# Graph layer with two layer norms: who waits for whom at a PSUM bank of the dense stage

## Chip, core and metric

The kernel runs on one core of one Trainium2 chip. The metric is the device time of one execution in microseconds (us). The kernel before took 872.72 us (median of three runs, 870.72 to 872.73).

## What is computed

A message-passing layer over 100,000 nodes with 48 features and 25,000 edges, in float32, cut to what matters here:

```
gate = silu(edge_attr @ W1.T + b1) @ W2.T + b2 + adapt_logit
msg  = gate * h[dst] * (cw * mj)[:, None]
agg  = segment_sum(msg, src) / clip(segment_sum(mj, src), 1e-8)[:, None]
x1   = h + agg
l    = (x1 - mean(x1)) / sqrt(var(x1) + 1e-5) * gamma + beta
out  = layernorm(h + l)
```

The first three lines run over edges; the last three run over nodes, and each node's 48 features are normalised twice.

## The kernel before

**Sparse stage** (to about 645 us). 49 chunks of 512 edges pass through all engines: gathers of node rows, a small network on the edge attributes, messages, and scatters with addition into the DRAM tensor `sums` (50 floats a node: message sum, weight, and a projected sum). Meanwhile x is loaded into the SBUF tensor `xc` and centred. Nothing in it is touched by the change.

**Dense stage** (from about 645 us). The nodes lie as 128 partitions by 782 columns of 48 features. They are worked through in 46 tiles of 17 columns (`CJ` = 17, `NST` = 46), numbered 0 to 45. The work on one tile is spread over seven turns: in turn n, every engine does its own step for the tiles n, n-1, ... n-6, in an order written out by hand in each engine's `turn_t(n, f, on)`, where `on(lag)` says whether tile n - lag exists. `turns` writes out ten turns, loops over 24 and writes out the rest. f is a number known when the program is built, from which buffer numbers come.

What one tile goes through:

- SyncE (SP queue) fetches its part of `sums` and, at the end, stores the output (L374, L379).
- VectorE, turn n: sum of the squares (L884, both norms at once, tiles n-2 and n-5), product of tile n with the inverse weight into `y_t` (L893, which needs TensorE to be done with tile n-4), reciprocal of the standard deviations (L912), the **output rows of tile n-5 that fall to VectorE** (L927, semaphore `s_op`), its part of the product with gamma (L941), a column of means (L949). Every second turn it also prepares two tiles' inverse weights (L838, L848, L856, L867).
- GpSimd, turn n: y + x for tile n-1 (L475), product with gamma for tile n-3 (L479), scaling by the first norm for tile n-2 (L484, needs L912).
- TensorE, turn n: the **z tile** n-4, in PSUM. It is built by adding four products for each of the two parts of `SPLIT`, columns 0 to 9 and 10 to 16: beta (L1062, bf16), x (L1063), the mean term (L1067) and y (L1072), the last three with float32 operands. The two parts lie in two PSUM banks of 512 floats each (`row_z`). There are `ZRING` = 3 z tiles in PSUM.
- ScalarE, turn n: the **output columns of tile n-6 that fall to ScalarE** (`scaled`, L580, one instruction for each column, semaphore `s_o`), square root (L596), squares of z tile n-4 (L601, needs L1072) and of y (L606).

The output of a tile is z times one reciprocal for each node. `outs(f)` tells how many columns ScalarE does: `OC` = 12 of 17, for tile 44 8, for tile 45 none. VectorE does the rest, so of a usual tile ScalarE reads all of bank 0 and columns 10 and 11 of bank 1, and VectorE reads columns 12 to 16 of bank 1. Two waits keep this in order. ScalarE's copies of a tile begin when VectorE's rows of the same tile are done:

```
act.wait_ge(s_op, n - 5)
if f < NST + 5:
    scaled(f - 6, (f - 1) % 2, 0, outs(f - 6)).then_inc(s_o, 1)
```

TensorE begins a z tile when both engines are done with the tile three before it:

```
if f - 4 >= ZRING:
    pe.wait_ge(s_o, k - (ZRING - 1))
    pe.wait_ge(s_op, k - (ZRING - 1))
    pe.sem_inc(s_pe, 1)
```

That tile is n-7 in turn n, and ScalarE's copies of it are in turn n-1.

Of the kernel before, what the change touches and what calls it, by code (L numbers as in the profile page):

```python
# [58 lines left out]
CA = 10  # L59
XP = 9  # L60
TRING = 4
NST = XJ // CJ
# [20 lines left out]
ZRING = 3  # L83
# [5 lines left out]
def gnn_resnorm(nc, x, table, src_row, dst_col, src_col, weight, attr, z_rows, z_before, w1, b1, w2, emb_t, adapt_t,  # L89
# [3 lines left out]
    with ctx:  # L93
# [3 lines left out]
        def sem(name):  # L97
            return ctx.enter_context(nc.semaphore(name))
# [180 lines left out]
                             "s_z", "s_o", "s_op"))  # L279
        s_gam, s_vd = sem("s_gam"), sem("s_vd")  # L280
        s_vr, s_vx = sem("s_vr"), sem("s_vx")

        block = ctx.enter_context(nc.Block())

        def nth(c, first, ring, each):

            if isinstance(c, int):
                return (c // ring + 1) * each

            return (c - first % ring) * (each // ring) + each  # L290

        def row_z(q, a, b):

            n = int(a >= CA)
            return p_z[q][:, n, (a - n * CA) * H:(b - n * CA) * H].rearrange("p (j k) -> p j k", k=H)

        def outs(f):

            return OC_END[f - NST] if f >= NST - 2 else OC
# [191 lines left out]
        def _(act):  # L491
# [84 lines left out]
            def scaled(f, h, a, b):  # L576

                q = f % TRING
                for j in range(a, b):
                    last = nc.scalar.activation(z_t[q][:, j, :], row_z(f % ZRING, j, j + 1)[:, 0, :], ACT.Copy,  # L580
                                                scale=rs[h][:, CJ + j, :])
                return last

            def turn_t(n, f, on):
                if on(6):
                    act.wait_ge(s_rs, n - 2)
                    act.wait_ge(s_out[(f - 6) % TRING], nth(n - 6, f - 6, TRING, 16))
                    act.wait_ge(s_op, n - 5)
                    if f < NST + 5:
                        scaled(f - 6, (f - 1) % 2, 0, outs(f - 6)).then_inc(s_o, 1)  # L590
                if on(2) or on(5):
                    a, b = 0 if on(2) else CJ, 2 * CJ if on(5) else CJ
                    act.wait_ge(s_ss, n - 1)
                    if f >= 3:
                        act.wait_ge(s_rs, n - 2)
                    nc.scalar.activation(sd[:, a:b, :], ss[:, a:b, :], ACT.Sqrt, scale=1.0 / H, bias=eps[:, :]).then_inc(s_sd, 1)  # L596
                if on(4):
                    k, q = n - 4, (f - 4) % TRING
                    act.wait_ge(s_z, k + 1)
                    for a, b in SPLIT:  # L600
                        last = nc.scalar.activation(sq[:, CJ + a:CJ + b, :], row_z((f - 4) % ZRING, a, b), ACT.Square)  # L601
                    last.then_inc(s_q2, 1)
                if on(1):
                    k, q = n - 1, (f - 1) % TRING
                    act.wait_ge(s_y, k + 1)
                    nc.scalar.activation(sq[:, 0:CJ, :], y_t[q], ACT.Square).then_inc(s_q1, 1)  # L606
# [348 lines left out]
        @block.tensor  # L955
        def _(pe):
            mm = nc.tensor.matmul
            pe.wait_ge(s_w, 16 * LOADS)

            mm(p_hid[0:G, 0:NZ], adps[:, :], embs[:, :], start=True, stop=True).then_inc(s_vt, 1)  # L960
            pe.wait_ge(s_set, SET_VTS)
            mm(p_pair[0:NZ, 0:NZ], vts[:, :], embs[:, :], start=True, stop=True).then_inc(s_pair0, 1)
            pe.wait_ge(s_set, SET_TOTAL)
            pe.wait_ge(s_cst, 10)

            def spread(c, f):

                pe.wait_ge(s_zb, c + 1)
                if f >= 1:
                    pe.wait_ge(s_apart, c)  # L970
                for t in range(C):
                    last = mm(p_type[:, t * P:(t + 1) * P], zb[:, t:t + 1].broadcast_to([P, P]), ident[:, :],  # L972
                              start=True, stop=True)
                last.then_inc(s_bc, 1)

            def layer1(c, f):

                pe.wait_ge(s_row[f % RING], nth(c, f, RING, 32))
                if f >= 1:
                    pe.wait_ge(s_si, c)  # L980
                pe.sem_inc(s_pe, 1)
                mm(p_hid[0:A * H, 0:B * P], w1s, att[f % RING], start=True, stop=True).then_inc(s_g1, 1)

            def pairs(c, f):

                pe.wait_ge(s_oh, c + 1)
                if f >= 1:
                    pe.wait_ge(s_ad, c)
                for t in range(C):
                    for n in range(3):  # L990
                        last = mm(p_pair[:, t * NZ:(t + 1) * NZ], onehot[0:NZ, t * P:(t + 1) * P], pair[n],  # L991
                                  start=(n == 0), stop=(n == 2))
                last.then_inc(s_aa, 1)

            def layer2(c, f):

                pe.wait_ge(s_si, c + 1)
                if f >= 1:
                    pe.wait_ge(s_gp, c)
                for b in range(B):  # L1000
                    last = mm(p_gate[:, b * A * H:(b + 1) * A * H], hid[:, b * P:(b + 1) * P], w2s,  # L1001
                              start=True, stop=True)
                last.then_inc(s_g2, 1)

            def lookup(c, f):

                pe.wait_ge(s_ab, c + 1)
                for g in range(2):
                    if f >= 1:
                        pe.wait_ge(s_found, 2 * c - (1 - g))  # L1010
                    for b in range(2):
                        t = 2 * g + b
                        for k in range(ZK):
                            last = mm(p_look[g][:, b * ZW:(b + 1) * ZW], above[f % 2][:, k, t * P:(t + 1) * P],  # L1014
                                      zdiff[:, k, :], start=(k == 0), stop=(k == ZK - 1))
                    last.then_inc(s_look, 1)

            def group(c, f):

                pe.wait_ge(s_msg, c + 1)  # L1020
                if f >= 1:
                    pe.wait_ge(s_ev, c)
                mk = mask[f % 2]
                for k in range(C):
                    for t in range(k, C):
                        o = (t * (t + 1) // 2 + k) * P
                        last = mm(p_agg[:, k * S:(k + 1) * S], mk[:, o:o + P], rhs[:, t, :], start=(t == k), stop=(t == C - 1))  # L1027
                last.then_inc(s_ag, 1)

            def turn(c, f, more=True):  # L1030
                if more:
                    spread(c + 1, f + 1)
                    layer1(c + 1, f + 1)
                if f >= 1:
                    group(c - 1, f - 1)
                if more:
                    pairs(c + 1, f + 1)
                    layer2(c + 1, f + 1)
                    lookup(c + 1, f + 1)

            spread(0, 0)
            layer1(0, 0)
            pairs(0, 0)
            layer2(0, 0)
            lookup(0, 0)
            for c in range(NCH - 1):
                turn(c, c)
            turn(NCH - 1, NCH - 1, more=False)
            group(NCH - 1, NCH - 1)

            def turn_t(n, f, on):
                if not on(4):
                    return
                k, q, w = n - 4, (f - 4) % TRING, (f - 4) % ZRING
                if f - 4 >= ZRING:
                    pe.wait_ge(s_o, k - (ZRING - 1))
                    pe.wait_ge(s_op, k - (ZRING - 1))
                    pe.sem_inc(s_pe, 1)  # L1060
                for a, b in SPLIT:
                    mm(row_z(w, a, b), ones[:, :], bet_k[:, :, :].broadcast_to([BK, b - a, H]), start=True, stop=False)  # L1062
                    mm(row_z(w, a, b), identf[:, :], xc[:, bass.ds(k * CJ + a, b - a), :], start=False, stop=False)  # L1063
                pe.wait_ge(s_vs, k + 1)
                pe.sem_inc(s_pe, 1)
                for a, b in SPLIT:
                    mm(row_z(w, a, b), mean_w[:, :], vsum[q][:, a:b, :].broadcast_to([P, b - a, H]), start=False, stop=False)  # L1067
                pe.wait_ge(s_v, k + 1)
                pe.wait_ge(s_vd, k + 1)
                pe.sem_inc(s_pe, 1)  # L1070
                for a, b in SPLIT:
                    last = mm(row_z(w, a, b), identf[:, :], y_t[q][:, a:b, :], start=False, stop=True)  # L1072
                last.then_inc(s_z, 1)

            turns(pe, turn_t)
# [59 lines left out]
```

## Time and profile before

| | |
|---|---|
| median of three runs | 872.72 us |
| profiled execution, its own time | 874.54 us |
| its span | 872.4 us |
| busy share of the span: TensorE matmul, weight load | 74%, 58% |
| VectorE, ScalarE, GpSimd | 81%, 55%, 82% |
| mean granted clock of TensorE | 0.743 of full speed |

The profile describes one execution. Its span begins and ends with the recorded instructions, and the execution's own time is 2.1 us longer. Busy shares are means over both stages, so they say little on either. An instruction is named by its line in the program; "<-" behind an idle time names what ended it, and "issue" an idle time in which the engine waited for nothing that the profile shows. PEld is TensorE's weight load, which runs beside its matmuls; ends of matmuls are modelled. Merged rows of the timeline give the start of the first of the instructions, the time to the end of the last, and their number behind an x.

### The profile page before, as it was taken

The numbers are of one execution on the slowest core, as the hardware profiler recorded it, in microseconds if no ns is written. First come the engines' busy times: TensorE is split into PE (matmuls) and PEld (weight loads), VectorE is DVE, ScalarE is ACT, GpSimd is POOL, SyncE is SP. The second block draws the span as 40 slices with busy tenths as digits, with TensorE's granted clock in tenths as the row PEclk, the third lists the DMA queues.
The fourth block names the chain that finished last, engine by engine and source line by source line (L and its number), as shares of the span: only waits on it lengthen the run. The fifth ranks groups of instructions, "written<-read, shape, count | busy, mean of one in ns | idle before, by whom it ended". The sixth has DMA issues, their size and how long they took to land.

```text
span 872.4 us, 13894 instructions
## 1 busy us (share of the span) xinstructions
PE 646.7 (74%) x3490; PEld 501.7 (58%) x3490; DVE 709.5 (81%) x2424; ACT 477.1 (55%) x1316; POOL 713.9 (82%) x544
## 2 busy tenths in 40 slices
PE   0576786686866757668778587578519999999996
PEld 0466676675755757667677476567404555555553
DVE  5583999898989889889888587568847999999995
ACT  0545555444444454445445243244116999999996
POOL 7778888888888888888888878877659999999993
PEclk9975766767667686776655555555758999999999
DMA  7997444445444444454443434342253555555532
GB/s 238 405 409 202 92 92 83 81 86 87 87 87 86 76 68 82 86 88 87 87 86 55 83 51 87 51 69 15 11 154 121 185 184 190 177 194 178 196 116 114
DMA packets 76103, 107.44 MB, mean 123 GB/s; under 512 B 36978, under 2 KB 55938, under 8 KB 74242
## 3 DMA queue, kind: packets, MB, share of 16 engines
q1 hardware_dynamic: 40416, 95.55, 32.8%
q0 software_dynamic: 34496, 10.06, 15.6%
q10 hardware_dynamic: 1122, 1.04, 0.4%
q8 instruction: 27, 0.44, 0.2%
q14 instruction: 42, 0.34, 0.1%
HBM read 62.32 MB, written 44.29 MB: 122 GB/s over the span
## 4 chain that ended last, share of the span: by engine, by line
POOL 33%; PE 25%; DMA 17%; issue 13%; DVE 9%; ACT 1%; ACTq 0%; SPq 0%; POOLq 0%; DVEq 0%
POOL sums L457 25%; DMA sums<-arena 11%; POOL arena L443 8%; PE ps L1072 7%; PE ps L1063 7%; PE ps L1067 7%; DMA arena<-in_attr 3%; PE ps L1062 2%; DVE arena L717 2%; DVE ps L700 1%; DVE ps L761 1%; DMA bet<-in_beta 1%; DMA arena<-in_table,arena 1%; DVE ps L778 1%; DMA arena<-sums 1%
## 5 line engine op out<-in xcount | busy, mean ns | idle before, releaser
L457 POOL DMA_INDIRECT sums<-arena x196 | 309.8, 1580 | 69.7 <-issue 58.2
L443 POOL DMA_INDIRECT arena<-in_table,arena x196 | 194.7, 994 | 59.8 <-issue 50.3
L1014 PE MATMUL ps<-arena 128*128 128x196 bf16 x784 | 131.7, 358 | 59.0 <-ACT arena L515 58.9
L1027 PEld LDWEIGHTS ps<-arena 128*128 128x128 f32 x980 | 161.6, 252 | 14.6 <-DVE arena L807 6.4
L1027 PE MATMUL ps<-arena 128*128 128x50 f32 x980 | 155.3, 329 | 6.1 <-DVE arena L807 6.1
L1014 PEld LDWEIGHTS ps<-arena 128*128 128x128 bf16 x784 | 109.7, 144 | 72.8 <-ACT arena L515 65.2
L515 ACT ACTIVATE arena<-arena 128x512 bf16<-128x512 int32 x196 | 130.0, 716 | 27.9 <-DMA arena<-in_attr 14.8
L580 ACT ACTIVATE arena<-ps,rs 128x48 f32<-128x48 f32 x536 | 107.8, 334 | 7.2 <-DVE arena L927 6.0
L522 ACT ACTIVATE arena<-ps,arena 128x512 bf16<-128x512 f32 x49 | 33.6, 686 | 141.3 <-PE ps L972 141.3
L542 ACT ACTIVATE arena<-ps,arena 128x48 f32<-128x48 f32 x196 | 60.6, 389 | 90.3 <-issue 82.2
L717 DVE SCALAR_TENSOR_TENSOR arena<-arena 128x128 f32<-128x128 int32 x196 | 99.7, 546 | 0.0
L475 POOL TENSOR_TENSOR arena<-arena,xc 128x816 f32<-128x816 f32 x46 | 88.0, 1913 | 6.7 <-DVE arena L893 6.7
L1067 PE MATMUL ps<-arena,mean_w 128*128 128x480 f32 (+1 forms) x184 | 72.0, 514 | 21.9 <-DVE arena L949 21.9
L884 DVE TENSOR_REDUCE ss<-arena 128x34 f32<-128x1632 f32 (+1 forms) x49 | 85.3, 1740 | 2.4 <-ACT arena L601 1.8
L700 DVE SCALAR_TENSOR_TENSOR ps<-arena,ps 128x196 f32<-128x196 bf16 x196 | 74.5, 422 | 14.9 <-PE ps L1014 14.5
L1063 PE MATMUL ps<-xc,identf 128*128 (+2 forms) x184 | 80.6, 524 | 0.0
L484 POOL TENSOR_TENSOR arena<-arena,rs 128x816 f32<-128x816 f32 x46 | 71.6, 1557 | 8.1 <-DVE rs L912 6.8
L1072 PE MATMUL ps<-arena,identf 128*128 128x480 f32 (+1 forms) x184 | 72.1, 515 | 1.0 <-POOL arena L479 1.0
L991 PE MATMUL ps<-arena 119*128 119x119 bf16 x588 | 55.7, 267 | 19.2 <-DVE ps L761 16.9
L1001 PE MATMUL ps<-arena 97*128 97x96 f32 x196 | 47.5, 387 | 28.8 <-ACT arena L542 28.4
L1067 PEld LDWEIGHTS ps<-arena,mean_w 128*128 128x128 f32 x184 | 35.2, 192 | 51.5 <-issue 43.0
L991 PEld LDWEIGHTS ps<-arena 119*128 119x128 bf16 x588 | 49.9, 131 | 23.1 <-issue 18.2
(115 smaller groups left out, 1114.4 us busy)
## 6 DMA issues: line engine op xcount, KB each, us to landing
sums<-xc SPq DMA_DIRECT2D x14, 1400.0 KB, 23.8
out<-arena SPq DMA_DIRECT2D x45, 408.0 KB, 2.4
xc<-in_x SPq DMA_DIRECT2D x44, 408.0 KB, 4.5
arena<-in_src_row SPq DMA_DIRECT2D x49, 256.0 KB, 3.3
arena<-sums SPq DMA_DIRECT2D x45, 225.0 KB, 2.6
arena<-sums SPq DMA_DIRECT2D x45, 200.0 KB, 2.4
arena<-in_attr SPq DMA_DIRECT2D x49, 80.0 KB, 4.0
arena<-in_table,arena POOLq DMA_INDIRECT x196, 4.2
```

The lines of the kernel that those rows point to most:

```text
L443: pool.indirect_dma_start(tg[r][:, t, :], None, table, bass.IndirectOffsetOnAxis(ap=cols[:, g:g + 1], axis=0)).then_inc(s_tg[r], 16)
L457: pool.indirect_dma_start(sums, bass.IndirectOffsetOnAxis(ap=idx[r][:, t:t + 1], axis=0), agg[q][:, t, :], None, compute_op=ALU.add).then_ ...
L475: nc.gpsimd.tensor_tensor(y_t[q], y_t[q], xc[:, bass.ds(k * CJ, CJ), :], ALU.add).then_inc(s_y, 1)
L515: last = nc.scalar.activation(above[f % 2][:, k, :], row[f % RING], ACT.Sign, bias=edge[:, k:k + 1])
L580: last = nc.scalar.activation(z_t[q][:, j, :], row_z(f % ZRING, j, j + 1)[:, 0, :], ACT.Copy, scale=rs[h][:, CJ + j, :])
L717: last = V.scalar_tensor_tensor(mask[q][:, o:o + (t + 1) * P], row[r][:, 0:(t + 1) * P], srcf[:, bass.ds(c * C + t, 1)], tri[:, (C - 1 - t ...
L991: last = mm(p_pair[:, t * NZ:(t + 1) * NZ], onehot[0:NZ, t * P:(t + 1) * P], pair[n], start=(n == 0), stop=(n == 2))
L1014: last = mm(p_look[g][:, b * ZW:(b + 1) * ZW], above[f % 2][:, k, t * P:(t + 1) * P], zdiff[:, k, :], start=(k == 0), stop=(k == ZK - 1))
L1027: last = mm(p_agg[:, k * S:(k + 1) * S], mk[:, o:o + P], rhs[:, t, :], start=(t == k), stop=(t == C - 1))
L1063: mm(row_z(w, a, b), identf[:, :], xc[:, bass.ds(k * CJ + a, b - a), :], start=False, stop=False)
L1067: mm(row_z(w, a, b), mean_w[:, :], vsum[q][:, a:b, :].broadcast_to([P, b - a, H]), start=False, stop=False)
L1072: last = mm(row_z(w, a, b), identf[:, :], y_t[q][:, a:b, :], start=False, stop=True)
```

## The change

ScalarE's copies of a tile are cut in two. Columns 0 to 9, all in bank 0, no longer wait for VectorE's rows and count a new semaphore, `s_oa`, when done. Columns 10 and 11, in bank 1, wait for VectorE's rows and count `s_o` as before. TensorE's first two matmuls of a z tile, on bank 0, wait for `s_oa` alone; its next two, on bank 1, wait for `s_o` and `s_op`. Tiles 44 and 45, of which ScalarE does 8 columns and none, are handled as before. The added lines shift line numbers: L580 becomes L581, L596 L600, L601 L605, L606 L610, L1062 L1068, L1063 L1069, L1067 L1073, L1072 L1078.

```diff
--- before.py
+++ after.py
@@ -279,6 +279,7 @@
                              "s_z", "s_o", "s_op"))
         s_gam, s_vd = sem("s_gam"), sem("s_vd")
         s_vr, s_vx = sem("s_vr"), sem("s_vx")
+        s_oa = sem("s_oa")
 
         block = ctx.enter_context(nc.Block())
 
@@ -585,9 +586,12 @@
                 if on(6):
                     act.wait_ge(s_rs, n - 2)
                     act.wait_ge(s_out[(f - 6) % TRING], nth(n - 6, f - 6, TRING, 16))
+                    o = outs(f - 6)
+                    if o > CA:
+                        scaled(f - 6, (f - 1) % 2, 0, CA).then_inc(s_oa, 1)
                     act.wait_ge(s_op, n - 5)
-                    if f < NST + 5:
-                        scaled(f - 6, (f - 1) % 2, 0, outs(f - 6)).then_inc(s_o, 1)
+                    if o:
+                        scaled(f - 6, (f - 1) % 2, CA if o > CA else 0, o).then_inc(s_o, 1)
                 if on(2) or on(5):
                     a, b = 0 if on(2) else CJ, 2 * CJ if on(5) else CJ
                     act.wait_ge(s_ss, n - 1)
@@ -1054,11 +1058,13 @@
                 if not on(4):
                     return
                 k, q, w = n - 4, (f - 4) % TRING, (f - 4) % ZRING
-                if f - 4 >= ZRING:
-                    pe.wait_ge(s_o, k - (ZRING - 1))
-                    pe.wait_ge(s_op, k - (ZRING - 1))
-                    pe.sem_inc(s_pe, 1)
                 for a, b in SPLIT:
+                    if f - 4 >= ZRING and a == 0:
+                        pe.wait_ge(s_oa, k - (ZRING - 1))
+                    elif f - 4 >= ZRING:
+                        pe.wait_ge(s_o, k - (ZRING - 1))
+                        pe.wait_ge(s_op, k - (ZRING - 1))
+                        pe.sem_inc(s_pe, 1)
                     mm(row_z(w, a, b), ones[:, :], bet_k[:, :, :].broadcast_to([BK, b - a, H]), start=True, stop=False)
                     mm(row_z(w, a, b), identf[:, :], xc[:, bass.ds(k * CJ + a, b - a), :], start=False, stop=False)
                 pe.wait_ge(s_vs, k + 1)
```

ScalarE at the start of one turn of the dense stage, behind L606 of the turn before; the kernel before (`ps` is PSUM with the z tiles, `rs` the reciprocals; `s_out1` is the store of the output buffer):

```order
L606 ACTIVATE arena<-arena 128x816 [waits s_y]
L580 ACTIVATE arena<-ps,rs 128x48 [waits s_op,s_out1,s_rs]
L580 ACTIVATE arena<-ps,rs 128x48 x11
L596 ACTIVATE sd<-ss,eps 128x34 [waits s_rs,s_ss]
L601 ACTIVATE arena<-ps 128x480 [waits s_z]
L601 ACTIVATE arena<-ps 128x336
```

The same place in the changed kernel:

```order
L610 ACTIVATE arena<-arena 128x816 [waits s_y]
L581 ACTIVATE arena<-ps,rs 128x48 [waits s_out1,s_rs]
L581 ACTIVATE arena<-ps,rs 128x48 x9
L581 ACTIVATE arena<-ps,rs 128x48 [waits s_op]
L581 ACTIVATE arena<-ps,rs 128x48
L600 ACTIVATE sd<-ss,eps 128x34 [waits s_rs,s_ss]
L605 ACTIVATE arena<-ps 128x480 [waits s_z]
L605 ACTIVATE arena<-ps 128x336
```

The wait for `s_op` has moved from the first copy to the eleventh, and nothing has changed its place.

TensorE, the last z tile of the stage, before:

```order
L1062 MATMUL ps<-bet_k,ones 128x480 [waits s_o,s_op]
L1063 MATMUL ps<-xc,identf 128x480
L1062 MATMUL ps<-bet_k,ones 128x336
L1063 MATMUL ps<-xc,identf 128x336
L1067 MATMUL ps<-arena,mean_w 128x480 [waits s_vs]
L1067 MATMUL ps<-arena,mean_w 128x336
L1072 MATMUL ps<-arena,identf 128x480 [waits s_v,s_vd]
L1072 MATMUL ps<-arena,identf 128x336
```

The same z tile in the changed kernel:

```order
L1068 MATMUL ps<-bet_k,ones 128x480 [waits s_oa]
L1069 MATMUL ps<-xc,identf 128x480
L1068 MATMUL ps<-bet_k,ones 128x336 [waits s_o,s_op]
L1069 MATMUL ps<-xc,identf 128x336
L1073 MATMUL ps<-arena,mean_w 128x480 [waits s_vs]
L1073 MATMUL ps<-arena,mean_w 128x336
L1078 MATMUL ps<-arena,identf 128x480 [waits s_v,s_vd]
L1078 MATMUL ps<-arena,identf 128x336
```

The waits for `s_o` and `s_op` stand at the third matmul, the first on bank 1, and the first matmul waits for `s_oa`. All other rows are as before.

## Rows read from the trace of the kernel before

**Rows 1.** Stretch: PE, PEld, DVE, ACT, POOL busy us, granted clock, DMA share, GB/s.
```profile
740.00:760.00 20.00, 19.91 (x62) 10.05 (x60) 18.86 (x35) 18.64 (x73) 19.56 (x14) 1.00 0.55 189
```

**Rows 2.** Waits of all engines, 663 to 857 us: total us, times, longest.
```profile
DVE arena L893 <- PE ps L1072: 15.3, 38, 1.6
...
ACT arena L580 <- DVE arena L927: 6.0, 25, 0.3
POOL arena L484 <- DVE rs L912: 4.5, 17, 1.0
```

**Rows 3.** Timeline, 744.8 to 755.7 us: start, us, instruction, idle time before.
```profile
744.86 1.53 PE L1072 MATMUL ps<-arena,identf 128*128 128x480 f32 x4
...
746.44 0.36 PE L1062 MATMUL ps<-bet_k,ones 65*128 65x480 bf16 x1
...
746.50 1.00 DVE L893 TENSOR_TENSOR arena<-arena,ps 128x816 f32<-128x816 f32 x1 [0.30 <-PE ps L1072]
...
747.42 0.36 DVE L912 RECIPROCAL rs<-sd 128x34 f32<-128x34 f32 x1
...
747.82 0.41 DVE L927 TENSOR_TENSOR arena<-ps,rs 128x240 f32<-128x240 f32 x1
...
748.34 2.41 ACT L580 ACTIVATE arena<-ps,rs 128x48 f32<-128x48 f32 x12 [0.22 <-DVE arena L927]
...
750.86 0.10 PEld L1062 LDWEIGHTS ps<-bet_k,ones 65*128 65x128 bf16 x1 [0.28 <-issue]
...
750.95 0.37 PE L1062 MATMUL ps<-bet_k,ones 65*128 65x480 bf16 x1
...
751.23 1.00 DVE L893 TENSOR_TENSOR arena<-arena,ps 128x816 f32<-128x816 f32 x1 [0.43 <-PE ps L1072]
...
754.05 1.53 PE L1072 MATMUL ps<-arena,identf 128*128 128x480 f32 x4
...
755.62 0.36 PE L1062 MATMUL ps<-bet_k,ones 65*128 65x480 bf16 x1
...
755.69 1.00 DVE L893 TENSOR_TENSOR arena<-arena,ps 128x816 f32<-128x816 f32 x1 [0.34 <-PE ps L1072]
```

**Rows 4.** Timeline, ScalarE, 743.1 to 747.3 us.
```profile
743.11 0.88 ACT L606 ACTIVATE arena<-arena 128x816 f32<-128x816 f32 x1
...
743.88 2.41 ACT L580 ACTIVATE arena<-ps,rs 128x48 f32<-128x48 f32 x12
...
747.24 0.88 ACT L606 ACTIVATE arena<-arena 128x816 f32<-128x816 f32 x1
```

**Rows 5.** Timeline: start of z tile 2, then the drain, 856 to 861 us.
```profile
663.64 0.37 PE L1062 MATMUL ps<-bet_k,ones 65*128 65x480 bf16 x1
...
856.26 0.37 PE L1062 MATMUL ps<-bet_k,ones 65*128 65x480 bf16 x1
...
857.26 2.42 ACT L580 ACTIVATE arena<-ps,rs 128x48 f32<-128x48 f32 x12
...
860.45 0.10 PEld L1062 LDWEIGHTS ps<-bet_k,ones 65*128 65x128 bf16 x1
...
860.73 0.37 PE L1062 MATMUL ps<-bet_k,ones 65*128 65x480 bf16 x1
```

**Rows 6.** Timeline, GpSimd, 668.6 to 673.2 us.
```profile
668.66 1.11 POOL L479 TENSOR_TENSOR arena<-arena,gam 128x432 f32<-128x432 f32 x1
669.74 1.56 POOL L484 TENSOR_TENSOR arena<-arena,rs 128x816 f32<-128x816 f32 x1
...
673.12 1.12 POOL L479 TENSOR_TENSOR arena<-arena,gam 128x432 f32<-128x432 f32 x1
```

**Rows 7.** Timeline: bank 1 of the z tile begun at 746.44.
```profile
747.10 0.10 PEld L1062 LDWEIGHTS ps<-bet_k,ones 65*128 65x128 bf16 x1 [0.21 <-issue]
...
747.50 0.31 PE L1062 MATMUL ps<-bet_k,ones 65*128 65x336 bf16 x1
```

**Rows 8.** Timeline: L1072 at the start of the dense stage.
```profile
655.34 3.06 PE L1072 MATMUL ps<-arena,identf 128*128 128x480 f32 x4 [1.02 <-POOL arena L479]
```

## Prediction

> **What bounds the kernel now.** I read the table of stretches first. Up to about 650 us the sparse stage runs, which the change does not touch; from 660 to 860 us the dense stage runs, and every stretch of 20 us there looks like the one shown: TensorE's matmuls cover 19.9 of 20 us, GpSimd 19.6, ScalarE 18.6, VectorE 18.9, granted clock 1.00, the upper of the two levels, 2.4 GHz [rows 1]. Four engines are nearly full, so this view cannot say which one sets the pace. The end of a matmul is modelled, so 19.9 does not prove that TensorE is full either.
>
> Next, the table of waits over the stage: VectorE waited 15.3 us for TensorE's last matmuls of a z tile (L893), ScalarE 6.0 us for VectorE's rows (L580 behind L927), GpSimd 4.5 us for the reciprocal L912 [rows 2]. The reader is to see that each engine waits somewhere: no single engine is the bound, a ring through several is.
>
> The timeline shows that ring. I follow it in one turn, n. VectorE's product L893 starts at 746.50, L912 at 747.42, the rows L927 at 747.82 and end at 748.23; ScalarE's twelve copies L580 start 0.11 us later, at 748.34, and end at 750.75; TensorE's weight load for the next z tile starts 0.11 us after that, at 750.86, its matmul at 750.95; that tile's last four matmuls end at 754.05 + 1.53 = 755.58; L893 starts at 755.69 [rows 3]. From L893 to the L893 two turns later is 9.19 us, so 4.60 us a turn. The turn before has the same tie: copies at 743.88 + 2.41 = 746.29 [rows 4], z tile at 746.44 [rows 3]. The mean of the stage: z tile 2 starts at 663.64, z tile 44 at 856.26 [rows 5]; 192.62 / 42 intervals = **4.586 us a turn**.
>
> **How low a turn can go.** In the drain nothing holds TensorE: tile 44 starts at 856.26, ScalarE's copies end at 857.26 + 2.42 = 859.68, the weight load of tile 45 goes at 860.45 and its matmul at 860.73 [rows 5]. So a free turn of TensorE is **4.47 us**. GpSimd, between L479 at 668.66 and the next L479 at 673.12 without a wait, takes 4.46 us [rows 6]. VectorE: 751.23 - 746.50 less the 0.43 us it waited is 4.30, 755.69 - 751.23 less 0.34 is 4.12; mean 4.21 [rows 3]. ScalarE: L606 to an L580 that follows closely is 0.77 us (743.11 to 743.88) but 1.10 us when VectorE's rows hold it (747.24 to 748.34), so 748.34 - 743.88 - 0.33 = 4.13 us [rows 3, 4]. If the ring lets go, TensorE at 4.47 and GpSimd at 4.46 set the pace together.
>
> The trace-analysis page of the Trainium skill ("Perfetto Trace Analysis", section "Identifying the Most-Contended Engine") says that matmul busy time is no measure of TensorE's headroom and that the busy share of weight loads is one. Here that share is 10.05 of 20 us [rows 1], about half; read that way TensorE could give up far more than 0.12 us a turn. The free turn of 4.47 us in the drain speaks against it, and the measurement decides.
>
> **The change, part by part.**
>
> 1. ScalarE: columns 0 to 9 (first bank) no longer wait for L927 of VectorE. They still follow L606 and need L912 of the turn before, which ended at 747.42 + 0.36 = 747.78 [rows 3]. So in a turn like the one shown they start 0.77 us after L606, at 748.01 instead of 748.34: 0.33 us earlier. In the other kind of turn (743.88) they start when they did.
> 2. ScalarE: columns 10 and 11 wait for L927. It ended at 748.23, and ten copies take 10/12 of 2.41 = 2.0 us, to 750.0, so that wait is met long before and I cost it at nothing. Queued behind it on ScalarE are the square root L596 and the squares. If its cover (1.8 us of copies) were gone, they would be late by the same amount. No row shows such a wait between two copies; bounds: 0, since L580 started 0.77 us after L606, which lasts 0.88, and so overlapped it across its own waits [rows 4], and 0.2 us, one copy's share of the 2.41. I take 0, by that row; with 0.2 ScalarE's turn is 4.33, still under 4.47.
> 3. TensorE: the first two matmuls of a z tile (L1062, L1063 on bank 0) wait for the ten copies only. They are released 0.41 us earlier for the two columns, and 0.33 us more where item 1 counts: 0.41 to 0.74 us a turn. TensorE lacks 4.586 - 4.47 = 0.116 us a turn on average, and 0.20 where it lacks most: the turns here took 750.95 - 746.44 = 4.51 and 755.62 - 750.95 = 4.67 [rows 3]. The release is larger than the lack in every turn.
> 4. TensorE: the wait for all twelve copies and for VectorE's rows, with its semaphore increment, moves to bank 1's first matmul. That one started at 747.50, 1.06 us after bank 0's at 746.44 [rows 3, 7]; its weight load had gone at 747.10, 0.40 us ahead [rows 7]. All twelve copies would be done at 748.01 + 2.41 = 750.42, and bank 1 of the next tile is wanted at about 751.9: met 1.5 us ahead. TensorE passes one wait more a turn than before. Its price is in no row; bounds: 0, since the free turn of 4.47 us holds three places with such waits and is all but filled by its matmuls, and 0.11 us a turn, the delay of a weight load behind a late release (750.75 to 750.86). I take 0, because the 0.40 us of lead hides a delay of 0.11.
> 5. VectorE, GpSimd and the queues of SP: same instructions, same waits. Stores (L379) wait for all rows and all copies as before.
>
> What is late next: ring TensorE, squares, copies, TensorE. L1072 ended at 744.86 + 1.53 = 746.39, the copies could start at 748.01, 1.62 us later; ten copies take 2.0, the release to the matmul 0.20 (750.75 to 750.95), the tile 4.63 (750.95 to 755.58) [rows 3]: 8.45 us for two turns, 4.23 a turn, under 4.47.
>
> **Sum.** 42 intervals x (4.586 - 4.47) = **4.9 us**. The drain after tile 44 had no wait at L1062 [rows 5] and stays. The sparse stage gives 0. Against the profiled execution, 874.54 us (span 872.4 and 2.1 around it), that is 869.6. The median of the runs shown, 872.72, is 1.8 us lower than the profiled execution, so I give **867.8 us**, 0.56% less. With 0.11 us lost in each turn (item 4's bound) the gain is 42 x 0.006 = 0.3 us; with a turn of 4.46 it is 5.3.
>
> **Rivals.**
> - *Half a gain.* GpSimd (4.46) and TensorE (4.47) are tied through L912 and L479, and VectorE alternates 4.30 and 4.12; such near ties leave small waits, for example 0.06 us a turn: 4.53 us, gain 2.4 us, 870.4. For it: GpSimd already waits 4.5 us for L912 and has almost no slack. Against: that ring has room. L893's start to L912's end is 1.28 us, L484's start to L479's 673.12 - 669.74 = 3.38, L479 1.12, L1072 1.53, three handovers of some 0.1: 7.6 us, in the 8.94 of two turns [rows 3, 6].
> - *The wait only moves.* The second bank's wait cuts TensorE's stream in each tile as the first's did, or GpSimd is the true pace: 872.4. Against: the 0.40 us of lead [rows 7], and that GpSimd does wait [rows 2].
> - *Slower: the clock.* TensorE now has a place where it can pause inside a tile. If its granted clock fell to the lower level, a turn would take about twice 4.47: four L1072 took 3.06 us at the stage's start and 1.53 later [rows 3, 8]. One such turn costs 4.4 us and takes back nearly all; from two on the kernel is slower: 872.72 - 4.9 + 2 x 4.47 = 876.8. Against: 1.00 was granted in every stretch from 660 to 860 us although TensorE paused 0.1 to 0.2 us in each turn [rows 1]. "TensorE: Matmul & The Clock Gate" in the Trainium skill (section "A second HAM failure mode: psum-queue depth-cycling") tells of a kernel whose clock swung between its levels because TensorE paused briefly as it went from bank to bank. By that rule this stage should swing already; the trace does not agree.
>
> **Chances.** Forecast (4.47 to 4.50 us a turn, gain 3.6 to 5.3) 0.70; half a gain 0.14; the wait only moves 0.11; slower 0.05. A measurement of this kernel can tell about 0.3% from no change, 2.6 us. Faster by more: 0.70 and half of the 0.14 = 0.77; within: 0.07 + 0.11 = 0.18; slower 0.05. Range: from 865.4 (the fastest of the three runs shown, 870.72, less 5.3) to 871.4 (a gain of 1.3); it leaves out the last two cases and little of the second.
>
> **What would show it.** Right: z tiles start 4.47 to 4.50 us apart from tile 3 to 44; ScalarE's wait for L927 gone; the weight load of a tile goes some 0.28 us ahead of its matmul, as at 860.45, not 0.09; VectorE's wait for L1072 falls from 15.3 us by about 42 x 0.116 = 4.9; GpSimd's busy share of 20 us rises toward 20. Item 4 is wrong if bank 1's L1062 starts over 1.1 us after bank 0's. The whole is wrong if the mean turn stays at 4.55 or more with GpSimd never waiting, or if the granted clock drops in any stretch of the stage.

## The result, and the profile after

The changed kernel takes **868.75 us** (median of 16 runs, 865.2 to 872.72), the kernel before 873.26 us (median of 16 runs, among them the three shown above). The ratio is 0.9941, 95% interval 0.9925 to 0.9957: 0.59% faster, clear of the 0.3% that can be told from no change. The forecast for the time was 867.8 us, 0.56% less. The profiled execution took 869.73 us, with a span of 867.6 us; that of before had 872.4.

First the z tiles. Timeline of the changed kernel: the starts of z tiles 2 and 3, then of tiles 44 and 45.

```profile
663.72 0.37 PE L1068 MATMUL ps<-bet_k,ones 65*128 65x480 bf16 x1
...
668.18 0.37 PE L1068 MATMUL ps<-bet_k,ones 65*128 65x480 bf16 x1
...
851.45 0.37 PE L1068 MATMUL ps<-bet_k,ones 65*128 65x480 bf16 x1
...
855.91 0.37 PE L1068 MATMUL ps<-bet_k,ones 65*128 65x480 bf16 x1
```

From tile 3 to tile 44 this is 183.27 us in 41 intervals, **4.470 us** each. Counted as in the prediction, from tile 2 at 663.72, it is 187.73 / 42 = 4.470, against 4.586 [rows 5]. So the turns give 42 x 0.116 = 4.9 us. Tile 2 starts 0.08 us later than before, and from tile 44 to the end of the span it is 16.15 us against 872.4 - 856.26 = 16.14. The span fell by 4.8: all of it lies between tile 2 and tile 44, where the forecast put it.

Stretches of the changed kernel: TensorE matmul, weight load, VectorE, ScalarE, GpSimd busy us, granted clock, DMA share, GB/s.

```profile
740.00:760.00 20.00, 20.00 (x64) 10.91 (x64) 19.09 (x39) 18.78 (x70) 19.84 (x15) 1.00 0.55 192
760.00:780.00 20.00, 20.00 (x63) 10.76 (x63) 18.99 (x35) 18.91 (x77) 20.00 (x14) 1.00 0.58 192
```

TensorE covers 20.00 of 20 us and GpSimd 19.84 and 20.00, where it was 19.91 and 19.56 [rows 1]. The granted clock is 1.00, as before.

Waits over the stage (total us, times, longest) in the changed kernel:

```profile
DVE arena L897 <- PE ps L1078: 10.2, 34, 1.4
ACT sd L600 <- DVE ss L888: 9.7, 21, 0.9
...
POOL arena L485 <- DVE rs L916: 1.6, 3, 0.9
```

ScalarE's wait for VectorE's rows, 6.0 us before [rows 2], is gone. VectorE's wait for the last matmuls fell from 15.3 to 10.2 us, GpSimd's for the reciprocal from 4.5 to 1.6. One wait grew much: ScalarE's square root for the sum (L600 behind L888), from 0.9 to 9.7 us. It is the time that ScalarE now has to spare, since its copies begin and end sooner and VectorE's sum does not.

The timeline of two turns, to be laid beside [rows 3, 4]:

```profile
744.06 0.10 PEld L1068 LDWEIGHTS ps<-bet_k,ones 65*128 65x128 bf16 x1
744.30 0.37 PE L1068 MATMUL ps<-bet_k,ones 65*128 65x480 bf16 x1
...
744.57 1.00 DVE L897 TENSOR_TENSOR arena<-arena,ps 128x816 f32<-128x816 f32 x1 [0.26 <-PE ps L1078]
...
744.91 0.10 PEld L1068 LDWEIGHTS ps<-bet_k,ones 65*128 65x128 bf16 x1 [0.22 <-issue]
745.31 0.31 PE L1068 MATMUL ps<-bet_k,ones 65*128 65x336 bf16 x1
...
745.35 0.88 ACT L610 ACTIVATE arena<-arena 128x816 f32<-128x816 f32 x1
...
745.49 0.36 DVE L916 RECIPROCAL rs<-sd 128x34 f32<-128x34 f32 x1
...
745.88 0.41 DVE L931 TENSOR_TENSOR arena<-ps,rs 128x240 f32<-128x240 f32 x1
...
746.12 2.40 ACT L581 ACTIVATE arena<-ps,rs 128x48 f32<-128x48 f32 x12
...
747.39 1.53 PE L1078 MATMUL ps<-arena,identf 128*128 128x480 f32 x4
...
748.48 0.10 PEld L1068 LDWEIGHTS ps<-bet_k,ones 65*128 65x128 bf16 x1
...
748.76 0.37 PE L1068 MATMUL ps<-bet_k,ones 65*128 65x480 bf16 x1
...
748.90 0.32 ACT L600 ACTIVATE sd<-ss,eps 128x34 f32<-128x34 f32 x1 [0.38 <-DVE ss L888]
...
749.03 1.00 DVE L897 TENSOR_TENSOR arena<-arena,ps 128x816 f32<-128x816 f32 x1 [0.17 <-PE ps L1078]
...
749.91 0.88 ACT L610 ACTIVATE arena<-arena 128x816 f32<-128x816 f32 x1
...
750.68 2.40 ACT L581 ACTIVATE arena<-ps,rs 128x48 f32<-128x48 f32 x12
```

The copies start at 746.12, 0.77 us after L610, whose start is 745.35; VectorE's rows L931 end only at 745.88 + 0.41 = 746.29. The next turn has the same 0.77 (749.91 to 750.68). TensorE's weight load goes at 748.48 and its matmul at 748.76, 0.28 us later, as in the drain of before; in the ring it was 0.09 [rows 3]. Bank 1 starts 1.01 us after bank 0 (744.30 to 745.31), with its weight load 0.40 us ahead (744.91): its new wait cannot be seen.

### The profile page after: what moved, and what is told of

The parts are those of the page before. It is cut to its first block, busy times and chain, and to the rows that moved or that the text cites. A ratio compares the mean times of both kernels' runs of the same rounds, so it can differ in the third digit from the quotient of the medians.

```text
span 867.6 us, 13890 instructions
## 1 busy us (share of the span) xinstructions
PE 648.7 (75%) x3490; PEld 510.9 (59%) x3490; DVE 709.4 (82%) x2424; ACT 472.0 (54%) x1316; POOL 713.4 (82%) x544
## 4 chain that ended last, share of the span: by engine, by line
POOL 32%; PE 25%; DMA 18%; issue 13%; DVE 10%; ACT 1%; ACTq 1%; SPq 0%; POOLq 0%; DVEq 0%
POOL sums L458 24%; DMA sums<-arena 12%; POOL arena L444 8%; PE ps L1078 7%; PE ps L1069 7%; PE ps L1073 7%; DMA arena<-in_attr 3%; DVE arena L721 2%; PE ps L1068 2%; DVE ps L704 2%; DMA arena<-in_table,arena 1%; DVE ps L765 1%; DVE ps L782 1%; DMA bet<-in_beta 1%; DMA arena<-sums 1%
## 5 line engine op out<-in xcount | busy, mean ns | idle before, releaser
L581 ACT ACTIVATE arena<-ps,rs 128x48 f32<-128x48 f32 x536 | 107.4, 347 | 0.0
L476 POOL TENSOR_TENSOR arena<-arena,xc 128x816 f32<-128x816 f32 x46 | 88.0, 1914 | 7.0 <-DVE arena L897 7.0
L1073 PE MATMUL ps<-arena,mean_w 128*128 128x480 f32 (+1 forms) x184 | 72.1, 515 | 22.3 <-DVE arena L953 22.3
L888 DVE TENSOR_REDUCE ss<-arena 128x34 f32<-128x1632 f32 (+1 forms) x49 | 85.3, 1740 | 2.5 <-ACT arena L605 1.8
L1069 PE MATMUL ps<-xc,identf 128*128 (+2 forms) x184 | 79.4, 517 | 0.0
L485 POOL TENSOR_TENSOR arena<-arena,rs 128x816 f32<-128x816 f32 x46 | 71.6, 1556 | 4.1 <-DVE rs L916 3.9
L995 PE MATMUL ps<-arena 119*128 119x119 bf16 x588 | 58.9, 277 | 20.6 <-DVE ps L765 18.4
L1078 PE MATMUL ps<-arena,identf 128*128 128x480 f32 (+1 forms) x184 | 72.1, 515 | 1.0 <-POOL arena L480 1.0
L1005 PE MATMUL ps<-arena 97*128 97x96 f32 x196 | 51.0, 410 | 25.6 <-ACT arena L543 25.2
L995 PEld LDWEIGHTS ps<-arena 119*128 119x128 bf16 x588 | 52.5, 135 | 24.5 <-issue 19.5
L1073 PEld LDWEIGHTS ps<-arena,mean_w 128*128 128x128 f32 x184 | 35.3, 192 | 51.8 <-issue 43.4
```

## Experiments

The table gives the time, the ratio to the kernel before on the same chip with its 95% interval, and the mean distance of z tile starts from tile 3 to tile 44. The last is read from one profile each and is far sharper than the times, whose intervals span 0.3 to 0.5%: the five kernels of the table that have TensorE's waits by bank and the beta matmuls lie between 4.470 and 4.472. Whole spans of single profiles are less sharp: tile 3 starts anywhere from 665.15 to 668.94 us in the twelve of them, a scatter that lies ahead of the turns compared here.

| kernel | us (median) | ratio | us a turn |
|---|---|---|---|
| before | 873.26 | 1 | 4.584 |
| changed | 868.75 | 0.9941 (0.9925 to 0.9957) | 4.470 |
| ScalarE's half alone | 870.82 | 0.9953 (0.9931 to 0.9974) | 4.497 |
| TensorE's half alone | 868.19 | 0.9923 (0.9897 to 0.9949) | 4.470 |
| before, 10 columns on ScalarE | 870.21 | 0.9939 (0.9916 to 0.9962) | 4.475 |
| before, 11 columns | 870.33 | 0.9958 (0.9935 to 0.9980) | 4.520 |
| before, 13 columns | 876.31 | 1.0029 (1.0004 to 1.0053) | 4.653 |
| changed, 13 columns | 868.73 | 0.9947 (0.9927 to 0.9968) | 4.470 |
| changed, 8 gamma columns on GpSimd | 868.97 | 0.9941 (0.9915 to 0.9967) | 4.472 |
| changed, no beta matmuls | 865.71 | 0.9906 (0.9883 to 0.9930) | 4.435 |
| changed, both of these | 863.85 | 0.9884 (0.9860 to 0.9908) | 4.336 |
| changed, more waits on TensorE | 869.87 | 0.9949 (0.9930 to 0.9969) | 4.470 |

The two theories under test: **the ring** (a turn is half of the ring from L893 through copies and z tile to L893, or TensorE's own 4.47, whichever is longer) and **waiting by bank** (the gain comes from the separate waits for the banks as such). A third question is what bounds the changed kernel.

### Each half alone

ScalarE's half: the changed kernel with TensorE's old wait.

```diff
+                if f - 4 >= ZRING:
+                    pe.wait_ge(s_o, k - (ZRING - 1))
+                    pe.wait_ge(s_op, k - (ZRING - 1))
+                    pe.sem_inc(s_pe, 1)
                 for a, b in SPLIT:
-                    if f - 4 >= ZRING and a == 0:
-                        pe.wait_ge(s_oa, k - (ZRING - 1))
-                    elif f - 4 >= ZRING:
-                        pe.wait_ge(s_o, k - (ZRING - 1))
-                        pe.wait_ge(s_op, k - (ZRING - 1))
-                        pe.sem_inc(s_pe, 1)
```

> Only ScalarE's half of the change: ten copies without VectorE's wait, TensorE still waits for everything before bank 0. Ring theory: from the end of L1072 1.62 us to the first copy, 2.41 for twelve copies, 0.20 to the matmul, 4.63 for the tile = 8.86 us in two turns, 4.43 a turn, under TensorE's own 4.47; in every second turn the square root waits for VectorE's sum and the ring grows to about 9.0. So 4.47 to 4.51 us a turn from tile 3 to 44 and 3 to 5 us less than before. Rival, that the gain comes from TensorE waiting bank by bank: 4.55 or more a turn, under 1.5 us gained.

Measured: 4.497 us a turn. The timeline of this kernel (TensorE's weight load and matmul of bank 0, ScalarE's copies):

```profile
739.87 1.85 ACT L581 ACTIVATE arena<-ps,rs 128x48 f32<-128x48 f32 x9
...
741.83 0.09 PEld L1066 LDWEIGHTS ps<-bet_k,ones 65*128 65x128 bf16 x1 [0.58 <-issue]
741.86 0.36 PE L1066 MATMUL ps<-bet_k,ones 65*128 65x480 bf16 x1
...
743.45 2.40 ACT L581 ACTIVATE arena<-ps,rs 128x48 f32<-128x48 f32 x12
...
746.09 0.10 PEld L1066 LDWEIGHTS ps<-bet_k,ones 65*128 65x128 bf16 x1
...
746.37 0.37 PE L1066 MATMUL ps<-bet_k,ones 65*128 65x480 bf16 x1
```

The copies ahead of the tile at 741.86 end at 739.87 + 1.85 = 741.72, 0.11 us before its weight load, and its matmul starts 0.03 us after that load: still released by the copies. The one at 746.37 goes 0.28 us after it, free: 743.45 + 2.40 = 745.85 was early enough. So with twelve copies in it the ring sits just at TensorE's own turn and binds in some turns only, as the estimate of 8.86 and 9.0 us said.

TensorE's half: the changed kernel, but ScalarE waits for VectorE's rows before its first copy.

```diff
                     o = outs(f - 6)
+                    act.wait_ge(s_op, n - 5)
                     if o > CA:
                         scaled(f - 6, (f - 1) % 2, 0, CA).then_inc(s_oa, 1)
-                    act.wait_ge(s_op, n - 5)
```

> Only TensorE's half: the first copy still waits for VectorE's rows, TensorE starts bank 0 after ten copies. Ring theory: 9.19 us less two copies, 0.41, = 8.78 in two turns, 4.39 a turn, so TensorE's own 4.47 rules: 4.9 us less than before, ScalarE's wait for VectorE's rows still there (about 6 us in sum or more) and costing nothing. Rival, that VectorE's rows are what has to leave the ring: 4.55 or more a turn.

Measured: 4.470 us a turn. Waits of this kernel:

```profile
ACT arena L581 <- DVE arena L931: 2.2, 10, 0.3
```

The wait for VectorE's rows is there, 2.2 us where some 6 were expected, and costs nothing. The expectation held for the turn and missed the size of that wait. **Either half alone takes the ring under, or nearly under, TensorE's own turn**; together they only add room. The rival in each of the two expectations wanted 4.55 or more, and 4.497 and 4.470 rule both out; by time the halves can't be told apart.

### The length of the ring by other means

The number of ScalarE's columns in the kernel before, with no split by bank:

```diff
-OC = 12
+OC = 10
```

> The kernel before with 10 instead of 12 columns on ScalarE and no new semaphore, so no bank is split in time. Ring theory: 9.19 - 0.41 (two copies) + 0.10 (VectorE's two more columns) = 8.88 in two turns, 4.44, so 4.47 a turn and 4.5 to 5 us gained, as much as the change. Rival, that separate waits by bank are what helps: as before, 4.58 a turn.

Then 13 and, sent later, 11 in the same place:

> The kernel before with 13 columns on ScalarE. Ring theory: 9.19 + 0.20 - 0.05 = 9.34 in two turns, 4.67 a turn, 42 x 0.08 = 3.4 us slower than before. If another engine's own work set the pace (GpSimd 4.46, TensorE 4.47) one copy more would change nothing; if ScalarE's own work did (4.13 + 0.20 = 4.33) neither.

> The kernel before with 11 columns. Ring theory: 9.19 - 0.20 + 0.05 = 9.04 in two turns, 4.52 a turn, between the 4.586 of 12 columns and the 4.474 of 10; some 2.8 us less than before. If the ring is not what the copies lengthen, the turn jumps between 4.58 and 4.47 instead of lying between.

Measured: 4.475, 4.520, 4.584 and 4.653 us a turn for 10, 11, 12 and 13 columns; expected were 4.47, 4.52 and 4.67 for the three new ones. With 10 columns nothing is split, and the turn is the changed kernel's: the separate waits are one way to shorten the ring, not what the gain consists of. In that kernel ScalarE still waits, for the rows and, above all, for the sum:

```profile
ACT sd L596 <- DVE ss L884: 16.3, 41, 0.8
...
ACT arena L580 <- DVE arena L927: 5.7, 21, 0.3
```

With 13 columns the ring of the prediction can be read again, from L893 to the L893 two turns later (VectorE's product, ScalarE's copies, the weight load and matmul of the next z tile):

```profile
746.28 1.00 DVE L893 TENSOR_TENSOR arena<-arena,ps 128x816 f32<-128x816 f32 x1 [0.55 <-PE ps L1072]
...
748.07 2.59 ACT L580 ACTIVATE arena<-ps,rs 128x48 f32<-128x48 f32 x13 [0.18 <-DVE arena L927]
...
750.77 0.10 PEld L1062 LDWEIGHTS ps<-bet_k,ones 65*128 65x128 bf16 x1 [0.43 <-issue]
750.80 0.36 PE L1062 MATMUL ps<-bet_k,ones 65*128 65x480 bf16 x1
...
755.62 1.00 DVE L893 TENSOR_TENSOR arena<-arena,ps 128x816 f32<-128x816 f32 x1 [0.55 <-PE ps L1072]
```

755.62 - 746.28 = 9.34 us, the estimate. The mean of 4.653 is a little under half of that, since some pairs of turns are shorter. In the turns the loss is 41 x 0.069 = 2.8 us, under the 3.4 expected; by time it is 2.0 us, with an interval (0.3 to 4.6) that can't tell these apart.

The same edit on the changed kernel:

> The changed kernel with 13 columns on ScalarE: its bank 0 part stays at ten copies, the part behind VectorE's rows is three. Ring theory: the thirteenth copy is outside of what bank 0 waits for, and only lengthens ScalarE's own turn, 4.13 + 0.20 = 4.33: the turn stays at 4.47 to 4.50, time as the changed kernel's, where the same edit took the kernel before from 4.586 to 4.653. Rival, that the change only shortened the ring by two copies and no more is to be had: 4.53 or more.

Measured: 4.470 us a turn and 868.73 us. The thirteenth copy, which costs the kernel before 0.07 us a turn, costs the changed kernel nothing. This is the one thing that the split by bank gives and fewer columns don't: copies of bank 1 are out of the ring.

### What bounds the changed kernel

One column of the gamma product moved from GpSimd to VectorE:

```diff
-GA = 9
+GA = 8
```

> The changed kernel with 8 instead of 9 columns of the gamma product on GpSimd, one more on VectorE. GpSimd's own turn falls from 4.46 to about 4.35. If TensorE's stream of 4.47 is the new bound: 4.47 us a turn, time as the changed kernel's, GpSimd waits some 0.1 us a turn. If GpSimd shares the bound: up to 0.1 us a turn less, 4 us.

TensorE without the beta matmuls (beta is missing from the output):

```diff
                 for a, b in SPLIT:
                     ...
-                    mm(row_z(w, a, b), ones[:, :], bet_k[:, :, :].broadcast_to([BK, b - a, H]), start=True, stop=False)
-                    mm(row_z(w, a, b), identf[:, :], xc[:, bass.ds(k * CJ + a, b - a), :], start=False, stop=False)
+                    mm(row_z(w, a, b), identf[:, :], xc[:, bass.ds(k * CJ + a, b - a), :], start=True, stop=False)
```

> The changed kernel without the two beta matmuls of each z tile (L1068); beta is left out of the output. TensorE's own turn falls by 816 columns, 0.34 us, to 4.13. If TensorE alone is the bound the turn falls toward 4.2 to 4.3 (VectorE 4.21): 7 to 11 us less. If GpSimd is level with it, the turn stays at 4.46 and the time as the changed kernel's within 1 us. I expect 4.46.

Both edits together:

> Both: no beta matmuls (beta is left out of the output) and 8 gamma columns on GpSimd. Both ceilings are lifted, TensorE 4.13, GpSimd about 4.35; VectorE 4.26 mean, 4.35 in its heavy turn. Two-bound theory: 4.35 to 4.38 a turn, 4 to 5 us under the changed kernel though each edit alone gives nothing. If the ring through the copies is level with them: 4.45.

Relieving GpSimd alone: 4.472, no change; TensorE bounds. Relieving TensorE by 0.34 us alone: 4.435 in the mean. Timeline of that kernel (GpSimd's L476, L480, L485 and TensorE's first matmuls of a z tile):

```profile
741.62 1.91 POOL L476 TENSOR_TENSOR arena<-arena,xc 128x816 f32<-128x816 f32 x1
...
742.06 1.63 PE L1068 MATMUL ps<-xc,identf 128*128 x4
...
743.49 1.10 POOL L480 TENSOR_TENSOR arena<-arena,gam 128x432 f32<-128x432 f32 x1
...
744.55 1.55 POOL L485 TENSOR_TENSOR arena<-arena,rs 128x816 f32<-128x816 f32 x1
...
746.07 1.91 POOL L476 TENSOR_TENSOR arena<-arena,xc 128x816 f32<-128x816 f32 x1
...
746.51 1.63 PE L1068 MATMUL ps<-xc,identf 128*128 x4
```

GpSimd has no gap: 741.62 to 746.07 is 4.45 us, and the z tiles, 742.06 to 746.51, go at its pace. The mean is lower, because TensorE is behind GpSimd at the start of the stage and catches up: the turns from tile 3 on are 4.19, 4.21, 4.34 and 4.44 us, then 4.45. My expectation, the changed kernel's time within 1 us, missed: 3.0 us less by the medians. The spans are 3.2 us apart, of which 1.4 lie between tile 3 and tile 44, 1.2 before tile 3 (666.99 against 668.18) and 0.6 after tile 44. Of the 1.2, tile 1 to tile 3 makes 1.1: 8.63 us here, 9.77 in the changed kernel. The same two turns took 9.13 to 10.21 us in the ten kernels with beta, so part of the 1.1 may be scatter.

Both together: 4.336 us a turn, 4.9 us under the changed kernel by the medians. From 4.470, one edit gives 0.00, the other 0.035, both 0.134. **In its settled turns the changed kernel has two bounds at nearly the same height, TensorE at 4.47 and GpSimd at 4.46.** To relieve GpSimd alone gives nothing; to relieve TensorE alone gives 0.01 to 0.02 us in a settled turn, and what it gave beyond that (3.0 us in all) came at the two ends of the stage. No way was found here to take 0.1 us from TensorE's turn and keep beta, so no faster version was run.

### The price of a wait that is met

```diff
                 for a, b in SPLIT:
                     ...
+                    pe.wait_ge(s_v, k)
+                    pe.wait_ge(s_vd, k)
+                    pe.sem_inc(s_pe, 1)
                     mm(row_z(w, a, b), ones[:, :], bet_k[:, :, :].broadcast_to([BK, b - a, H]), start=True, stop=False)
...
                 for a, b in SPLIT:
+                    pe.wait_ge(s_v, k)
+                    pe.wait_ge(s_vd, k)
+                    pe.sem_inc(s_pe, 1)
                     mm(row_z(w, a, b), mean_w[:, :], vsum[q][:, a:b, :].broadcast_to([P, b - a, H]), start=False, stop=False)
```

> The changed kernel with eight more waits for long reached counts and four more semaphore increments on TensorE in each z tile, before each L1068 and each L1073. Prices the moved wait: if a met wait is hidden behind the running matmuls, 4.47 a turn and no change; if each place costs 0.05 us, 4.67 and 8 us more.

Measured: 4.470 us a turn, to the third digit the changed kernel's. Eight waits and four increments a tile cost nothing, so the one moved wait does not either.

## Why the prediction was right

The bound: right. The ring of 9.19 us is what the copies lengthen, by 0.045 to 0.07 us a turn for each column, as the series over 10 to 13 shows.

How low a turn can go: right. The free turn of 4.47 us, read off the drain, is the turn of the changed kernel, and GpSimd's 4.46 is confirmed by the kernel without beta. The busy share of weight loads rose from 10.05 to 10.91 of 20 us while TensorE had no gap left. The Trainium skill's "Perfetto Trace Analysis", section "Identifying the Most-Contended Engine", names that share as a measure of how close TensorE is to its limit; here a share of about half goes with a TensorE that sets the pace, and the measurement decides.

Item 1, copies 0.33 us earlier: right, 0.77 us after the squares in every turn. Item 2, the wait of columns 10 and 11 free: right, the twelve copies last 2.40 us against 2.41. Item 3, the release of bank 0: right, and larger than needed. The longest turn of the kernel before, 4.74 us from tile 14 to 15, lacked 0.27 and not the 0.20 that the item names as the most, but even the smallest release, 0.41, covers it. That either half would have been enough, or nearly, the prediction had not said. Item 4, the price of the moved wait: taken as 0 between 0 and 0.11, measured as 0 with eight more. Item 5: the same instructions, yes; that ScalarE would then wait for the sum for 9.7 us was not foretold. It is harmless, for ScalarE's own turn of 4.13 us has that room.

The sum: 4.9 us forecast, 4.9 in the turns of the profile, 4.5 by the medians; VectorE's wait for L1072 fell by 5.1 us, 4.9 forecast. That the spans of the two profiles differ by 4.8 too is in part luck: both reach tile 2 within 0.08 us of each other, where tile 3 starts up to 3.8 us apart in other profiles. The level, 867.8 against 868.75, is 1 us off: the median of three runs that it started from, 872.72, was 0.5 us under that of sixteen, and the rest is inside the interval of the ratio (0.32%, 2.8 us).

The rivals: half a gain did not happen, as the near tie of TensorE and GpSimd left hardly any wait between them (GpSimd's for L916, 1.6 us in the stage). The wait did not move to bank 1. The granted clock was 1.00 from 665 to 850 us in every kernel run here. The pause of 0.1 to 0.2 us a turn, which the prediction sets against the clock rival, stands not in [rows 1], where the matmuls cover 19.91 of 20 us; it follows from the turns of 4.51 and 4.67 us in [rows 3] against 4.47, and so is 0.04 to 0.20. The Trainium skill's "SBUF — State Buffer", section "Who interferes with whom", says that a VectorE instruction with at most one input in SBUF, outside of its two-port modes, does not contend with GpSimd. VectorE's instructions of this stage read at most one operand from SBUF (`ps` is PSUM); in which mode they ran, no view here shows. The trace agrees: GpSimd's L476 lasts 1914 ns in the mean and lasted 1913 in the kernel before, though both engines are busier. The one kernel with a longer record, 2008 ns, is taken up below.

## What to carry to other kernels

When four engines are each over 90% busy, look for the ring: follow one instruction's release back until it comes round to itself, and divide by the number of turns it spans. Then read each engine's own turn from a place where nothing holds it (the drain, a turn without a wait); the gain to be had is the difference, here 0.116 us a turn, whatever the wait that is removed looks like. Anything that shortens the ring by that much gives the whole gain, and the simplest of them, two columns fewer on ScalarE, did as well here as the new semaphore (4.475 and 4.470 us a turn).

## What was not expected of the hardware

One turn stands out in every kernel that runs at 4.47 us: from z tile 18 to 19 it is 4.68 to 4.74 us. In the changed kernel (TensorE's bank 0, VectorE's L852, TensorE's weight load and first matmul on y, next tile):

```profile
735.15 0.37 PE L1068 MATMUL ps<-bet_k,ones 65*128 65x480 bf16 x1
...
737.46 0.38 DVE L852 RECIPROCAL ps<-ps 128x34 f32<-128x34 f32 x1 [0.22 <-issue]
...
738.35 0.30 PEld L1078 LDWEIGHTS ps<-arena,identf 128*128 128x128 f32 x2 [0.48 <-issue]
738.38 1.61 PE L1078 MATMUL ps<-arena,identf 128*128 128x480 f32 x4
...
739.83 0.37 PE L1068 MATMUL ps<-bet_k,ones 65*128 65x480 bf16 x1
```

VectorE stood 0.22 us before L852 with nothing to wait for, and TensorE's weight load then 0.48 us. VectorE is there in turn 21, the last of the first pass through the loop, a few instructions ahead of the jump back, so the jump may be the cause; no run here tested it. It costs 0.2 us once.

GpSimd's instructions were recorded 0.09 us longer in the kernel with both edits than in the others, at the same distance from each other. GpSimd in that kernel (line, count, busy us, mean ns, idle before), and two rows of its timeline:

```profile
L476 POOL TENSOR_TENSOR arena<-arena,xc 128x816 f32<-128x816 f32 x37 | 74.3, 2008 | 0.0
L485 POOL TENSOR_TENSOR arena<-arena,rs 128x816 f32<-128x816 f32 x37 | 60.9, 1646 | 0.0
L480 POOL TENSOR_TENSOR arena<-arena,gam 128x384 f32<-128x384 f32 x37 | 40.4, 1092 | 0.0
...
740.19 1.63 POOL L485 TENSOR_TENSOR arena<-arena,rs 128x816 f32<-128x816 f32 x1
741.71 2.00 POOL L476 TENSOR_TENSOR arena<-arena,xc 128x816 f32<-128x816 f32 x1
```

With 8 gamma columns alone the means were 1916, 1558 and 1007 ns. Yet L485's start to L476's is 1.52 us in both kinds (740.19 to 741.71 with both edits, 744.55 to 746.07 without beta). Why the records are longer stays open. A mean duration on GpSimd is therefore no measure of its turn here; the distance of starts is.
